# Two stages of a graph-network kernel put in one block, with the first share moved into a search and the even rows ranked later

### Which function is being tuned?

```python
h = relu(layernorm(x))
R = (adj + I) / rowsum(adj + I)          # Xf is propagated with R
for s in range(2):                        # two steps
    Q, K = Xa @ W1, Xa @ W3
    logits = Q @ W2 @ K.T
    A = softmax(logits kept down to a cumulated probability of 0.9)
    Xf, Xa = R @ Xf, A @ Xa
    Z += Xf @ U1[s] + Xa @ U2[s]
x = x + layernorm(h + Z) * gamma + beta
```

### What was edited?

stage_head and stage_first become one block, stage_front, with no border between them. The turned h of all 16 tiles is kept on chip (turned_h), and the first share is computed from it between and behind the logits of the first four tiles. v32 is dropped: VectorE takes the low part of the values from PSUM. The even adjacency rows are ranked in the second stage, behind its loop.

```diff
-                product(pe, ps_u[:, b], pairs_of(t, u10)).then_inc(hu_ready, 1)
+        turned_h = m.room[:, 4 * N:8 * N].bitcast(F16).rearrange("p (t a c n) -> p t a c n", t=T, a=2, c=DC)
+                def first_share(t):
...
+                    wait(pe, hu_made, t - 3)
+                    product(pe, banks[4 + t % 4], pairs_of(t, u10)).then_inc(hu_ready, 1)
...
+                for t in range(T + 1):
+                    if t < T:
+                        turn_h(t)
+                    if t:
+                        values(t - 1)
+                        weighed(t - 1)
+                    if t < T:
+                        queries_keys(t)
                 for t in range(4):
                     logits_of(t)
-                    rows(t // 2, t % 2)
+                    first_share(2 * t)
+                    first_share(2 * t + 1)
+                for t in range(8, T):
+                    first_share(t)
+                for t in range(2):
+                    rows(t, 0)
+                    rows(t, 1)
```

ScalarE, and VectorE behind the head:

```diff
+                def takes(t):
+                    act.wait_ge(v_ready, t + 1)
+                    act.activation(xv[:, t, 0], ps_v[t % 2], ACT.Copy, scale=1.0 / SW).then_inc(v_high, 1)
+                    act.wait_ge(p_ready, t + 1)
+                    act.activation(m.qw[:, cols(t)], ps_q[:, P:2 * P], ACT.Copy, scale=1.0 / SW).then_inc(p_high, 1)
...
+                for t in range(3):
+                    sel.exponential(act, t)
+                    first_share(2 * t)
+                    first_share(2 * t + 1)
+                act.wait_ge(w_stored, 48)
+                sel.exponential(act, 3)
+                first_share(6)
+                panel_split(0)
+                for t in range(7, 10):
+                    first_share(t)
+                sum_row(0)
...
+                for t in range(4):
+                    sel.peak(dve, t)
+                sel.cut_below(dve, 0)
+                sel.gather_top(dve, 0)
+                low_panel(0)
+                sel.gather_top(dve, 1)
+                sel.sort_begin(dve, 0)
+                sel.sort_rounds(dve, 0, sel.M // 8)
                 low_panel(1)
...
+                sel.settle(dve, 0)
+                sel.cut_e(dve, 0, 0)
+                invert_rows(0)
+                sel.cut_e(dve, 0, 1)
+                sum_r(0)
```

The second stage; load_row brings one row block of 1 MB, and ScalarE also waits for four rankings before it writes sup of tile 0:

```diff
+                    if p == G:
+                        sp.wait_ge(turned_e, 4 * (T - 2))
+                        load_row(0)
+                        load_row(1)
...
+                        for i in range(2):
+                            sp.wait_ge(ranked, i + 1)
+                            load_row(2 + i)
                     sp.wait_ge(r_ready, t + 2)
+                    if p == G:
+                        for i in range(4, G):
+                            load_row(i)
...
                 scales(0, 4)
+                rank(0)
+                rank(1)
                 add_r(T - 2)
...
                 scales(6, 4)
+                rank(2)
                 add_r(T - 1)
+                rank(3)
                 dve.drain()
                 add_a(T - 1)
                 for i in range(T):
                     low_s(i)
...
+                    if i >= 8 and i % 2 == 0:
+                        rank(i // 2)
```

More of the change, by code:

```diff
@@ new lines, in stage_front @@
+        raw_u, raw_w, split_w = (area(0), area(2)), (area(0), area(2), area(0)), area(3).bitcast(F16).rearrange("p (a n) -> p a n", a=2)
+        x = panel[:, 0].rearrange("p a j n -> p (a j n)").bitcast(F32).rearrange("p (b n) -> p b n", b=4)
+        u10 = sb("u10", [P, 2, DC, D], F16)
+        split = {k: u10[:, i].rearrange("p (b a) n -> p b a n", b=2) for i, k in enumerate("ra")}
+        h = sb("h", [P, 2, D])
+        out32 = {k: h[:, i] for i, k in enumerate("ra")}
+        turned = sb("turned", [P, 2, 8 * P], F16)
@@ new lines, in stage_front @@
+        raw13 = turned[:, 0].bitcast(F32).rearrange("p (i c n) -> p i c n", i=2, c=DC)
+        raw2 = sb("raw2", [P, 1, P])
+        qs, hu = sb("qs", [P, 2, P], F16), sb("hu", [P, 2, D])
+        stats, moments, parts = sb("stats", [P, 2, 6]), sb("moments", [P, 2, 2]), sb("parts", [P, 2, 4])
+        row_sum = sb("row_sum", [P, 2, 2])
+        everything = m.ps("n_all", [P, 8 * 512], F32, ctx)
+        banks = [everything[:, 512 * i:512 * i + 512] for i in range(8)]
+        ps_l = everything[:, 0:N]
@@ L1297, in _ @@
                                      a["L0_gnn_W2"].rearrange("p (c n) -> p c n", c=1)).then_inc(raw2_loaded, 16)
-                sp.dma_start(raw_w.rearrange("p (c n) -> p c n", c=DC), chunked(a["L0_gnn_U1_0"])).then_inc(u_loaded[1], 16)
                 sp.dma_start(x[:, 3], x_view[3]).then_inc(loaded[3], 16)
[L1300 to L1305, removed]
+                sp.dma_start(raw_u[1].rearrange("p (c n) -> p c n", c=DC), chunked(a["L0_gnn_U1_0"])).then_inc(u_loaded[1], 16)
+                for t in range(1, T + 1):
+                    if t + 3 < T:
                         sp.wait_ge(made, t)
@@ L1324, in _ @@
[L1324 to L1393, removed]
-                def p_lows(t):
-                    dve.wait_ge(p_high, t + 1)
-                    dve.scalar_tensor_tensor(out=m.qw[half, cols(t)], in0=ps_q[half, 0, P:2 * P], scalar=1.0 / SW,
-                                             in1=m.qw[half, cols(t)], op0=ALU.mult, op1=ALU.subtract).then_inc(p_low, 1)
-                norm(0)
-                small_lows()
-                norm_end(0)
-                norm(1)
-                u_lows(0)
-                norm_end(1)
-                w2_low()
-                u_lows(1)
[L1408 to L1413, removed]
-                    norm_end(t + 2)
-                    if t % 2:
-                        rank(t - 1)
-                    if t - 1 in split_at:
-                        low_weight(split_at[t - 1])
-                    if t == 7:
-                        dve.wait_ge(panel_high, 1)
-                        dve.tensor_tensor(panel[:, 0, 1], raw_panel[:, :], panel[:, 0, 0], ALU.subtract).then_inc(panel_low, 1)
@@ L1423, in _ @@
-            @block.gpsimd
-            def _(pool):
-                def root(t):
-                    if t < T:
-                        b = t % 2
-                        pool.wait_ge(var, t + 1)
-                        pool.tensor_tensor(parts[:, b, 1:2], parts[:, b, 0:1], m.minus_half[:, 0:1], ALU.pow).then_inc(power, 1)
-                def low_h(t):
-                    if t < T:
-                        pool.wait_ge(high, t + 1)
-                        pool.tensor_tensor(xa[:, t, 1], h[:, t % 2], xa[:, t, 0], ALU.subtract).then_inc(low, 1)
-                root(0)
-                root(1)
-                low_h(0)
-                for t in range(T + 1):
-                    root(t + 2)
-                    low_h(t + 1)
-                    if t:
-                        pool.wait_ge(v_high, t)
-                        pool.tensor_tensor(xv[:, t - 1, 1], v32[:, (t - 1) % 2], xv[:, t - 1, 0], ALU.subtract).then_inc(v_low, 1)
@@ L1616, in _, with pairs_of, turn_h, values @@
             def _(pe):
+                def pairs_of(t, w):
+                    return [((turned_h[:, t, 0, c], turned_h[:, t, 1, c]), (w[:, 0, c], w[:, 1, c])) for c in range(DC)]
+                def turn_h(t):
+                    pe.wait_ge(h_low, t + 1)
+                    wait(pe, h_read, t - 1)
+                    transposes(pe, m, turn_bank(t), xa[:, t]).then_inc(h_turned, 1)
+                def values(t):
+                    if t == 0:
+                        pe.wait_ge(u_low, 1)
+                    wait(pe, v_low, t - 1)
+                    product(pe, ps_v[t % 2], pairs_of(t, u11)).then_inc(v_ready, 1)
+                def weighed(t):
+                    b = t % 2
+                    if t == 0:
+                        pe.wait_ge(small_low, 5)
+                    pe.wait_ge(q_low, t + 1)
+                    pe.wait_ge(k_low, t + 1)
+                    pe.matmul(ps_q[:, P:2 * P], m.w2[:, 0, 0], qs[:, b], start=True, stop=False)
+                    pe.matmul(ps_q[:, P:2 * P], m.w2[:, 1, 0], qs[:, b], start=False, stop=True).then_inc(p_ready, 1)
+                def queries_keys(t):
+                    if t == 0:
+                        pe.wait_ge(small_low, 4)
+                    pe.wait_ge(h_read, t + 1)
+                    wait(pe, p_low, t)
+                    parts_of = [(turned_h[:, t, 0, c], turned_h[:, t, 1, c]) for c in range(DC)]
+                    product(pe, ps_q[:, 0:P], [((m.w1[:, 0, c], m.w1[:, 1, c]), parts_of[c]) for c in range(DC)]).then_inc(q_ready, 1)
+                    product(pe, ps_k[:, 0:P], [((m.w3[:, 0, c], m.w3[:, 1, c]), parts_of[c]) for c in range(DC)]).then_inc(k_ready, 1)
+                def first_share(t):
+                    if t == 0:
+                        pe.wait_ge(u_low, 2)
+                        pe.wait_ge(h_read, T)
+                        pe.wait_ge(p_low, T)
+                        pe.wait_ge(k_low, T)
```

(162 more changed lines are left out.)

283 lines of the change are left out of this document (98 added, 185 removed).

### What did one profiled run look like?

One profiled execution on the slowest core, in us unless ns is written; L12 is line 12 of the kernel. 1 busy time (PEld: TensorE's weight loads), 2 busy tenths in 40 slices (PEclk: granted clock), 3 DMA queues, 4 the chain that ended last, 5 costly groups with the idle time before them and its releaser, 6 DMA issues. The chain is left out here.

```text
span 1554.8 us, 21927 instructions
## 1 busy us (share of the span) xinstructions
PE 1406.5 (90%) x7355; PEld 697.8 (45%) x7355; DVE 1126.4 (72%) x2939; ACT 653.3 (42%) x948; POOL 600.1 (39%) x1320
## 2 busy tenths in 40 slices
PE   5888729999999998899999999999999999996586
PEld 3544314554455444344454454455544444443343
DVE  5665478888888882447999999998633576768695
ACT  4555324443443412377446755673246122222233
POOL 2323150443134300046266767665163232231881
PEclk9999869999999999899999999999999999998698
DMA  4733354444535231601302121213130433341661
GB/s 156 262 137 145 120 191 149 149 149 156 169 136 182 96 109 37 247 35 48 129 28 95 40 84 69 95 43 132 64 102 1 161 129 142 117 180 42 179 202 64
DMA packets 54569, 185.59 MB, mean 119 GB/s; under 512 B 7090, under 2 KB 7090, under 8 KB 41524
## 3 DMA queue, kind: packets, MB, share of 16 engines
q1 hardware_dynamic: 44948, 160.55, 29.1%
q0 software_dynamic: 3840, 12.98, 3.0%
q10 hardware_dynamic: 5664, 10.62, 1.8%
HBM read 136.29 MB, written 47.84 MB: 118 GB/s over the span
## 5 line engine op out<-in xcount | busy, mean ns | idle before, releaser
L171 PE MATMUL p_out_a<-xa,room 128*128 128x512 f16 x512 | 194.3, 380 | 1.6 <-ACT p_a L1728 1.6
L172 PE MATMUL p_out_a<-xa,room 128*128 128x512 f16 x512 | 194.3, 380 | 0.0
L173 PE MATMUL p_out_a<-xa,room 128*128 128x512 f16 x512 | 194.3, 379 | 0.0
L1152 DVE MAX8 p_cand<-p_below 128x8 f32<-128x64 f32 (+1 forms) x832 | 121.3, 224 | 2.8
L963 ACT ACTIVATE room<-p_logits,p_table 128x2048 f32<-128x2048 f32 x32 | 62.7, 1960 | 139.3 <-DVE p_table L1138 139.3
L986 POOL TENSOR_SCALAR p_table<-p_table 128x2 f32<-128x2 f32 x16 | 10.0, 624 | 277.2 <-ACT room L963 276.6
L171 PE MATMUL l_all<-room,panel 128*128 128x512 f16 x256 | 97.2, 380 | 2.6 <-PEq L96 2.6
L171 PE MATMUL p_out_r<-xv,panel 128*128 128x512 f16 x256 | 97.4, 380 | 0.0
L172 PE MATMUL p_out_r<-xv,panel 128*128 128x512 f16 x256 | 97.4, 380 | 0.0
L173 PE MATMUL p_out_r<-xv,panel 128*128 128x512 f16 x256 | 97.3, 380 | 0.0
L172 PE MATMUL l_all<-room,panel 128*128 128x512 f16 x256 | 97.2, 379 | 0.0
(11 more groups left out here) (395 smaller groups left out, 3550.8 us busy)
## 6 DMA issues: line engine op xcount, KB each, us to landing
panel<-panels SPq DMA_DIRECT2D x32, 1024.0 KB, 4.8
room<-in_adj SPq DMA_DIRECT2D x24, 1024.0 KB, 6.8
room<-in_adj_panels SPq DMA_DIRECT2D x16, 1024.0 KB, 6.5
panels<-panel SPq DMA_DIRECT2D x16, 1024.0 KB, 8.9
near<-in_adj SPq DMA_DIRECT2D x8, 1024.0 KB, 6.9
table<-l_row ACTq DMA_DIRECT2D x16, 264.0 KB, 2.1
n_x<-in_x SPq DMA_DIRECT2D x16, 256.0 KB, 5.5
hu<-n_hu SPq DMA_DIRECT2D x16, 256.0 KB, 2.2
```

The lines of the kernel that those rows point to most:

```text
L171: pe.matmul(out, ah, bh, start=start and i == 0, stop=False)
L172: pe.matmul(out, ah, bl, start=False, stop=False)
L173: last = pe.matmul(out, al, bh, start=False, stop=stop and i == n - 1)
L1152: dve.max(self.cand[:, b, g], self.below[:, b, g * self.width:min(N, (g + 1) * self.width)])
```

### How long did it take before?

| what | value |
|---|---|
| median of 3 runs | 1558.04 us (1557.56 to 1558.05) |
| profiled execution, its own time | 1557.02 us |
| span of its profile | 1554.8 us |
| PE busy | 1406.5 us (90%) |
| VectorE (DVE) busy | 1126.4 us (72%) |
| ScalarE (ACT) busy | 653.3 us (42%) |
| GpSimd (POOL) busy | 600.1 us (39%) |
| mean granted PE clock | 0.962 |

### What happened to the run time?

Faster: a run takes 1.7% less time than it did.

| | before | after |
|---|---|---|
| median | 1557.81 us (1557.56 to 1558.05, 4 runs) | 1530.51 us (1527.67 to 1532.25, 4 runs) |
| ratio, 95% interval | | 0.9826 [0.9814, 0.9838] |
| profiled execution, own time | 1557.02 us | 1531.50 us |
| span of its profile | 1554.8 us | 1527.2 us |
| mean granted PE clock | 0.962 | 0.977 |

A forecast was written before the change was run, and what follows sets the result against it. The prediction took PE as the head's busiest engine, not full, waiting on the chain through q, k and their low parts. 33 us gained by the first turned e, 5 given back: 1558 - 33 + 5 = 1530 us, range 1518 to 1543.

The forecast's parts named there:

- the three things taken from the head: Head: 192 first-share matmuls (42 us) leave PE, two copies a tile leave ScalarE, rankings (18.3 + 18.2 us) leave VectorE.
- 6.3 us a tile: Head: each tile was to take 6.3 us where it was near 9, with 4.7 us of PE work left.
- an end near 125 us: Head: with the start and four weight splits it was to end near 125 us instead of 160.
- the open chain: Head, per tile: weighed queries, ScalarE copy, VectorE low part, next queries, left beside 4.7 us of PE work.
- 74 us of PE work, a little over the search: Pair 0: logits 8, share 42, two row blocks 22 us on PE, against 65 us of search; first turned e near 199 us.
- The price of the share: Head before: the first share's 192 matmuls, about 2.6 us a tile in order, were to take 42 us in all.
- 5 us back: End of second stage: returning rankings, 36 us of VectorE, and late x1 loads were to cost 5 us.
- the forecast's first reason: End of second stage: low parts of the support products wait behind the returned rankings; part of the 5 us loss.
- The forecast's second reason: End of second stage: late x1 loads queue behind four adjacency rows; part of the 5 us loss.
- The way to a slower end: Head near 155 us with PE at half clock, second stage's end stalled 20 us, pair 0 gaining nothing: 1565 us; slower: 0.04.

### Why was the prediction right, and where it was not?

The prediction gave 1530 us with a range of 1518 to 1543, and 1530.51 us were measured. That the two agree to 1 us is luck: the gain up to the start of the first propagate stage was forecast 10 us too small, and the losses behind it 11 us too small. The prediction named the three things taken from the head (the first shares on PE, two copies a tile on ScalarE, the rankings on VectorE), but it priced only the head as a whole and did not say which of them pays.

Four marks carry the account, in us from the start of the profile, before and after: the first matmul of the logits, where the first propagate stage begins (171.6, 119.2); the first turning of a cut e, at the end of pair 0 (232.2, 192.1); the last turning of that stage (591.1, 556.7); the first matmul of the last stage (1209.4, 1179.3).

**The main cause is the rankings' leaving the head.** With only the rankings of the even rows and their row loads left out of the old kernel, and its stage border and its idle search kept, it took 1530.48 us against 1554.8 (ratio 0.984), nearly as much as the whole change gains (0.983). With the rankings alone put back into the changed kernel it took 1558.21 us (ratio 1.002), and nothing of the gain was left. Why they cost so much is seen in the trace of the kernel before. VectorE's work from 136 to 144 us:

```profile
136.23 2.28 DVE L1377 MAX8 near_value<-room 128x8 f32<-128x2048 f32 x1
...
138.66 2.28 DVE L1379 FIND_INDEX8 near_index<-near_value,room 128x8 uint32<-128x2048 f32 x1
140.87 2.27 DVE L1383 SCALAR_TENSOR_TENSOR room<-room 128x2048 f16<-128x2048 f32 x1
143.17 0.29 DVE L1389 SCALAR_TENSOR_TENSOR n_qs<-n_q,n_qs 64x128 f16<-64x128 f32 x1
143.49 0.29 DVE L1392 SCALAR_TENSOR_TENSOR k_low<-n_q,k_high 128x128 f16<-128x128 f32 x1
```

PE's waits for the low part of k (k_low) in 0 to 240 us (us in total, times, longest), and two of the eight:

```profile
PE n_q L1526 <- DVE k_low L1392: 18.5, 8, 3.9
```

```profile
50.71 0.22 PE L1526 MATMUL n_q<-n_qs,w 128*128 128x128 f16 x1 [0.79 <-DVE k_low L1392]
...
143.93 0.27 PE L1526 MATMUL n_q<-n_qs,w 128*128 128x128 f16 x1 [3.87 <-DVE k_low L1392]
```

Two low parts of 0.29 us stand behind a ranking of 4.7 us, and PE runs out of other work. It happens at each of the eight rankings, but not alike. Four times the ranking stands alone, and PE waits 0.6 to 0.8 us, as at 50.71 us. Four times a split of 2.3 us follows it (the low part of a weight three times, of a panel once), the stretch is 7.0 us long, and PE waits 3.9 us, as at 143.93 us: these four make 15.5 of the 18.5 us. Without the rankings the same splits left no wait of PE for k_low. Whether moving the splits to tiles without a ranking would have done most of the work was not tried. In the changed kernel with the rankings put back the two sizes are 2.0 and 4.1 us.

Three of the four long waits lie in windows that lose clock as well: 0.83 at 60 to 100 us and 0.66 at 140 to 150 us in the kernel before, 1.00 at 40 to 120 us without the rankings.

```profile
140.00:150.00 10.00, 6.13 (x25) 2.80 (x25) 4.01 (x5) 1.91 (x4) 3.58 (x2) 0.66 0.56 211
```

By an estimate from these windows the lower clock is worth up to 10 us of full-clock time (40 us short by 0.17, 10 us by 0.34). With the 18.5 us of waits that is close to the 30.2 us by which the first logits came earlier without the rankings. That the length of the stretch counts and not VectorE's load, nor the row loads, was shown in the changed kernel by cutting each ranking in two pieces in the head: the same work, 19.9 us less until the first logits, ratio 0.989 instead of 1.002. "DVE: scalar operands, raw-bit mode, write accounting and state across instructions" of the Trainium skill says in "Flops that outlive an instruction" that VectorE's queue is one in-order queue; the trace agrees, as k_low at 143.49 us waits behind work that it does not need.

**Head, "6.3 us a tile" and an end near 125 us.** The tile is right: from the first to the last turning of h 6.4 us a tile ((109.0 - 12.5) / 15) where it was 9.3. PE waits 20.5 us for the low part of the weighed queries, in the open chain that the prediction named (weighed queries, ScalarE's copy, VectorE's low part, next queries). The sum was too small: with the border the first logits were forecast 42 us earlier and came 52.4 us earlier. As the tile was right, the 10 us lie around the tiles. The forecast had the new head end at 125 us, which leaves 24 us for the start and the weight splits beside 16 tiles of 6.3 us, and the first logits came at 119.2 us. It had the old head and its border end at 167 us (160 and 7), and the first logits came at 171.6 us there.

**Pair 0, "74 us of PE work, a little over the search".** The mechanism and size are right: 72.9 us from the first logits to the first turned e. The search was forecast at 65 us and took 59: it had been through already at 178 us (VectorE's first cut of e ends there), so PE bounds this stretch now, by 14 us. The stretch is 12.3 us longer than before; the share is moved, not hidden for nothing. What the move brings is the difference to a share in the head: with the shares alone back there the first turned e came 11.6 us later. The whole kernel then took 1547.85 us (ratio 0.995), so 19 us of the gain were gone; 6 of them pass between the first and the last turned e, where that variant also has another order of panel splits, and how much is due to that is not known. And the move brings the 11.6 us only because the rankings are gone: with them in the head, the first turned e came at 226.6 us with the shares in the head and at 226.7 with them moved. I read it so that the share had filled the waits that the rankings made (with the rankings in the head, PE waits 15.3 us for k_low beside the shares and 24.4 us without them). The parts of the change thus do not add up: either one put back takes most or all of the gain away. The price of the share was right at 42 us: matmuls of 512 columns start 0.21 to 0.22 us apart in the kernel before,

```profile
130.22 0.38 PE L171 MATMUL n_v<-room,n_turned 128*128 128x512 f16 x1
...
130.44 0.38 PE L172 MATMUL n_v<-room,n_turned 128*128 128x512 f16 x1
...
130.65 0.38 PE L173 MATMUL n_v<-room,n_turned 128*128 128x512 f16 x1
```

so 192 take 41 us. "TensorE: Matmul & The Clock Gate" of the Trainium skill gives, in "Back-to-back issue gap", 216 ns as the gap of a single isolated matmul of 512 columns and 131 ns for a sustained stream with weight loads. This is a stream with weight loads, and it shows 0.21 to 0.22 us; the measurement decides.

**Not in the forecast: 5.7 us are given back from the first to the last turned e.** From the first to the last turned e the changed kernel takes 364.6 us, the kernel before 358.9. The wait that goes with it stands in pair 1. VectorE after, in the order of the chain:

```profile
187.67 0.75 DVE L1788 SCALAR_TENSOR_TENSOR n_h<-n_all,inv_row,n_hu 128x512 f32<-128x512 f32 x1 [6.78 <-DMA n_hu<-hu]
...
190.91 2.29 DVE L1797 TENSOR_TENSOR panel<-room,panel 128x2048 f16<-128x2048 f32 x1 [2.18 <-ACT panel L1566]
...
201.54 2.29 DVE L1797 TENSOR_TENSOR panel<-room,panel 128x2048 f16<-128x2048 f32 x1 [3.96 <-ACT panel L1566]
203.75 2.48 DVE L1781 TENSOR_TENSOR room<-n_all,room 128x512 f16<-128x512 f32 x4
```

The first share of tile 0 lands late, then panel 2 is split. Only when that is done (193.2 us) is the load of panel 3 issued; ScalarE takes it at 199.6 us, VectorE splits it, and only then makes the low part of the first turned e. In the kernel before, one panel split stands ahead of that low part and not two. PE waits 5.0 us, and its clock is 0.66 in the window from 200 to 210 us. That the late landing starts it is argued from the order of these rows. A run that issued that load from ScalarE got the share only 0.6 us earlier against the first turned e, and PE still waited 5.2 us. The late landing is not the only way to such a wait: with the shares back in the head VectorE did not wait for their landing, and PE waited 4.5 us for a panel and 3.4 us for the low part. So the cause of this part stays open.

**End of the second stage, "5 us back".** It is 4.9: the gain falls from 35.0 us at this stage's last turned e (1117.4 against 1082.4 us) to 30.1 at the start of the last stage. With the rankings put back in the head this stretch took 92.0 us, as in the kernel before, and 96.9 us with them here. PE's waits there, before and after:

```profile
PE l_all L171 <- PEq L96: 2.6, 1, 2.6
PE p_logits L171 <- DVE room L2516: 2.1, 2, 1.1
PE p_logits L171 <- ACT p_below L2274: 0.3, 1, 0.3
```

```profile
PE l_all L171 <- PEq L96: 4.5, 1, 4.5
PE p_logits L171 <- DVE room L2548: 4.2, 5, 1.1
PE p_logits L171 <- ACT p_below L2296: 0.8, 2, 0.5
```

They grow by 4.5 us: the low parts of the support products stand behind the last rankings (the forecast's first reason). The last of these low parts, which the next stage waits for, is one of them:

```profile
1175.20 2.29 DVE L2544 FIND_INDEX8 near_index<-near_value,p_xb 128x8 uint32<-128x2048 f32 x1
1177.40 0.67 DVE L2548 SCALAR_TENSOR_TENSOR room<-p_logits,room 128x512 f16<-128x512 f32 x1
```

The forecast's second reason, late x1 loads, shows only as one wait of VectorE of 1.9 us. A ranking costs little here; I read it so that PE's own work between two of them (the last three begin 6.7 and 6.1 us apart) covers most of it.

**The way to a slower end**, an open chain that keeps PE at half clock, did not come: the granted clock of the head is 1.00 but for 0.91 at 40 to 60 us.

**Not in the forecast: the last stage takes 2.5 us more** (347.9 against 345.4 us). Its first matmuls start behind a wait of 4.5 us, some of them take 631 ns where none took over 380 before, and the clock is 0.74 from 1180 to 1185 us; up to the last product with a panel, 1.6 of the 2.5 us have passed (203.6 against 202.0 us).

The terms together: 52.4 us at the first logits, less 12.3 for the share in pair 0, less 5.7 in the rest of the first propagate stage, plus 0.6 up to the second stage's last turned e, less 4.9 at its end, less 2.5 in the last stage, is the 27.6 us of the spans. The forecast had 42, less 9, less 5: its gain in the head too small by 10 us, and its losses by 11 us, about half of that between the first and the last turned e of the first propagate stage, which it did not see.

### What carries over to other kernels?

Before a long independent operation is put on an engine, look at what stands behind it in that engine's order, what else stands beside it there, and how much other work the waiting engine has. In the kernel before, 4.7 us ahead of a 0.3 us link cost PE 0.8 us or less; with a split of 2.3 us in the same stretch it cost 3.9 us. With the clock and the moved share, a ranking in the head delayed the changed kernel's first logits by 4.2 us on average, and in pieces of 2.3 us by 1.7 us. Work moved into an idle stretch is worth what it cost where it stood, not its own length; if it filled waits there, take the cause of the waits away first, and then price the move. An engine's mean busy share (VectorE had 12 of 20 us in the head before) says nothing on this; the list of what PE waited for does.

### What did the runs show of the hardware?

- The granted clock fell together with short waits: in the kernel before, three of the four waits of 3.9 us lie in windows of 0.83, 0.83 and 0.66, while the fourth, at 110 us, lies in one of 1.00. With the rankings put back into the changed kernel, whose waits are of 2.0 and 4.1 us, five windows of 20 us have 0.91, 0.83, 0.83, 0.78 and 0.84. 15 waits of up to 1.9 us each in the changed head left it at 1.00 in all but one window (0.91).
- A 256 KB load of a first share that was issued within 3 us behind 3 MB of panel and row transfers took 10.4 us to land, where the median of all transfers of first shares, stores and loads, was 3.0 us.
- MAX8 and FIND_INDEX8 over 128x2048 float32 took 2.3 us each.
